# Graph network kernel: the attention column spread over the rows by four transposes, and all steps in a new order

### What does this kernel compute?

```python
def _L1_gnn_ref(hidden_state, adjacent_matrix, W, a):
    Wh = jnp.einsum('bsi,io->bso', hidden_state, W)
    Wh1 = Wh @ a[:OUT_F, :]
    Wh2 = Wh @ a[OUT_F:, :]
    e = Wh1 + jnp.swapaxes(Wh2, 1, 2)
    e = jax.nn.leaky_relu(e, negative_slope=ALPHA)
    attention = jnp.where(adjacent_matrix > 0.5, e, NEG_INF)
    attention = jax.nn.softmax(attention, axis=1)
    h_prime = jnp.einsum('bst,bto->bso', attention, Wh)
    return jax.nn.elu(h_prime)
...
x = _layernorm(x + _L0_gnn_ref(x, adj, ...), axis=-1)   # three graph convolutions
x = _layernorm(x + _L1_gnn_ref(x, adj, ...), axis=-1)   # attention
x = _layernorm(x + _L2_gnn_ref(x, adj, ...), axis=-1)   # mean over neighbours
x = _layernorm(x + _L3_gnn_ref(x, adj, ...), axis=-1)   # 8 heads, tanh(A * Xc Xp^T) Xp
```

### Which lines change?

Step `bc` no longer multiplies a matrix of ones with a diagonal tile `diag` (built by VectorE's step `dg` from the identity and `w1col`). It transposes, four times, one column of `w1col` repeated 128 times, into the four quarters of the same bank. Step `dg`, the tiles `ones` and `diag`, one memset at the start and one semaphore go. Besides, all lists of `ORDER` and the whole table `BANK` are replaced. The lists begin at another step of the same cycle, which lowers the number `ahead` of many steps by one without moving them; beyond that single steps have moved. Of the moves (numbers as in the list before): on GpSimd `mask3` goes from behind `xs0 xs1` to in front of `xs0 n4.0 n4.1 xs1`, `whole3` to in front of `mask0`, and `mask1` between `n2.0` and `n2.1`; on VectorE `m2` goes behind `u1 ag1 n3.1`, and `n2.1` behind `s2.0 s2.1`; on TensorE `ag0` goes in front of `aT0`, `ag1` in front of `aT1`, and `bc` in front of `A1`; on ScalarE `xs1` goes in front of `aT0`.

```diff
 ORDER = {
...
     "gpsimd": """
-        2.mask3 1.n3.0 1.n3.1 2.pL0 2.pL1 2.pL2 2.pL3 3.whole0 3.xb 3.whole1 3.whole2 3.mask0 3.mask1 2.n2.0
-        2.n2.1 2.af0 3.whole3 2.af1 3.mask2 3.n1.0 2.af2 3.n1.1 2.af3 1.n4.0 1.n4.1 4.xs0 4.xs1
+        1.af1 1.af2 2.n1.1 2.mask2 1.af3 2.mask3 3.xs0 0.n4.0 0.n4.1 3.xs1 1.n3.0 1.n3.1 2.pL0 2.pL1 2.pL2 2.pL3
+        3.whole0 3.xb 3.whole1 3.whole2 3.whole3 3.mask0 2.n2.0 3.mask1 2.n2.1 2.af0 3.n1.0
     """,
...
     "vector": """
-        1.Xc0 2.rdeg 3.s1.0 1.S0.0 1.S0.1 3.s1.1 2.y1 1.S1.0 1.S1.1 3.h1.0 2.er0 2.at0 1.S2.0 1.S2.1 2.n2.0
-        3.h1.1 2.er1 1.Xc1 1.S3.0 2.at1 1.S3.1 2.n2.1 3.s2.0 3.s2.1 1.S4.0 1.S4.1 3.a2.0 1.S5.0 1.S5.1 1.T0
-        2.zT0 1.S6.0 1.S6.1 3.n1.0 2.zT1 3.a2.1 1.S7.0 1.S7.1 3.n1.1 3.d0 2.G0 2.G1 1.T1 1.n4.0 3.d1 1.n4.1 2.u0
-        2.ag0 3.dg 2.n3.0 4.aT0 4.aT1 4.aT2 4.aT3 2.u1 3.m0 3.m1 2.ag1 3.m2 2.n3.1 4.g0.0 3.m3 4.g0.1 3.rs 2.vT0
-        2.vT1 3.wv0 3.wv1 2.Xl0 4.h0.0 4.h0.1 2.Xl1 3.y0
+        1.vT1 2.wv0 2.wv1 1.Xl0 3.h0.0 3.h0.1 1.Xl1 2.y0 1.Xc0 3.s1.0 1.S0.0 1.S0.1 3.s1.1 1.S1.0 1.S1.1 2.y1
+        1.S2.0 3.h1.0 1.S2.1 2.er0 2.at0 2.n2.0 3.h1.1 1.S3.0 1.Xc1 1.S3.1 2.er1 2.at1 3.s2.0 3.s2.1 2.n2.1
+        1.S4.0 1.S4.1 3.a2.0 3.n1.0 1.S5.0 1.S5.1 2.zT0 2.zT1 1.S6.0 1.S6.1 2.rdeg 3.a2.1 3.n1.1 1.S7.0 1.S7.1
+        3.d0 2.G0 2.G1 1.T0 1.T1 1.n4.0 1.n4.1 3.d1 2.u0 2.ag0 2.n3.0 4.aT0 4.aT1 4.aT2 4.aT3 3.m0 3.m1 2.u1
+        2.ag1 2.n3.1 3.m2 4.g0.0 3.m3 4.g0.1 2.vT0 3.rs
     """,
     "tensor": """
-        3.at0 2.Xc0 2.Xn0 2.Xn1 4.s1.0 4.s1.1 2.S0 3.at1 2.S1 4.a1.0 3.hp0 2.PV0 2.S2 4.a1.1 3.hp1 2.Xc1 2.PV1
-        2.S3 4.s2.0 4.s2.1 2.PV2 2.S4 2.PV3 4.a2.0 2.S5 3.zT0 2.T0 3.zT1 2.PV4 2.S6 4.a2.1 2.PV5 2.S7 3.G0 3.G1
-        2.PV6 2.PV7 3.A0 2.T1 5.aT0 5.aT1 3.ag0 3.ag1 5.aT2 5.aT3 3.A1 4.bc 5.a0.0 5.a0.1 3.vT0 3.vT1 5.w0.0
-        5.w0.1 3.Xp0 3.Xp1
+        1.S6 3.a2.1 1.PV5 1.S7 2.G0 2.G1 1.PV6 1.PV7 2.A0 1.T1 2.ag0 4.aT0 2.ag1 4.aT1 4.aT2 4.aT3 3.bc 2.A1
+        4.a0.0 4.a0.1 2.vT0 2.vT1 4.w0.0 4.w0.1 2.Xp0 2.Xp1 3.at0 2.Xc0 4.s1.0 2.Xn0 2.Xn1 4.s1.1 2.S0 3.at1
+        2.S1 4.a1.0 2.PV0 2.S2 3.hp0 4.a1.1 2.PV1 2.S3 2.Xc1 3.hp1 4.s2.0 4.s2.1 2.PV2 2.S4 4.a2.0 2.PV3 2.S5
+        3.zT0 2.T0 3.zT1 2.PV4
     """,
 }
...
 BANK = {
...
-    "bc": (4, (("dve_aT", 0, -1), ("dve_S", 15, 2),)),
...
+    "bc": (2, (("dve_S", 15, 2), ("dve_s1", 0, 0),)),
...
 }
...
-                elif name == "dg":
-
-                    dve.wait_ge(dve_d.sem, dve_d.at(b, 1))
-                    dve.wait_ge(zeroed, 5)
-                    dve.tensor_tensor(diag, ident[:].rearrange("p (o n) -> p o n", o=1).broadcast_to([P, T, P]),
-                                      w1col[:].rearrange("p (t o) -> p t o", o=1).broadcast_to([P, T, P]), ALU.mult)\
-                        .then_inc(dve_dg.sem, 1)
...
                 elif name == "bc":
 
-                    pe.wait_ge(dve_dg.sem, dve_dg.at(b, 0))
+                    pe.wait_ge(dve_d.sem, dve_d.at(b, 1))
                     free(name, b)
-                    pe.matmul(bank(name), ones[:], diag.rearrange("p t n -> p (t n)"), start=True, stop=True).then_inc(pe_bc.sem, 1)
+                    for t in tt:
+                        last = pe.transpose(bank(name)[:, t * P:(t + 1) * P], w1col[:, t:t + 1].broadcast_to([P, P]), ident[:])
+                    last.then_inc(pe_bc.sem, 1)
```

More of the change, by code:

```diff
@@ L20 @@
     "sync": """
-        3.LX 0.out 4.LA
+        0.out 4.LA 4.LX
     """,
     "gpsimd": """
-        2.mask3 1.n3.0 1.n3.1 2.pL0 2.pL1 2.pL2 2.pL3 3.whole0 3.xb 3.whole1 3.whole2 3.mask0 3.mask1 2.n2.0
-        2.n2.1 2.af0 3.whole3 2.af1 3.mask2 3.n1.0 2.af2 3.n1.1 2.af3 1.n4.0 1.n4.1 4.xs0 4.xs1
+        1.af1 1.af2 2.n1.1 2.mask2 1.af3 2.mask3 3.xs0 0.n4.0 0.n4.1 3.xs1 1.n3.0 1.n3.1 2.pL0 2.pL1 2.pL2 2.pL3
+        3.whole0 3.xb 3.whole1 3.whole2 3.whole3 3.mask0 2.n2.0 3.mask1 2.n2.1 2.af0 3.n1.0
@@ L26 @@
     """,
     "scalar": """
[L28 to L32, removed]
+        1.S0.1 3.r1.0 3.h1.0 1.S1.0 1.S1.1 2.er0 2.ex0 1.S2.0 1.S2.1 3.r1.1 3.h1.1 1.Xc1 2.er1 2.ex1 3.s2.0
@@ L33 @@
+        1.S3.0 3.s2.1 1.S3.1 1.S4.0 1.PV0 1.S4.1 2.zT0 2.zT1 1.S5.0 1.S5.1 1.S6.0 1.S6.1 3.deg 1.S7.0 1.S7.1
+        2.G0 2.G1 1.PV1 2.A0 4.xs0 4.xs1 4.aT0 4.aT1 4.aT2 4.aT3 3.z0 3.z1 2.A1 3.z2 3.e0 3.e1 3.p0 3.p1 4.g0.0
+        3.z3 3.e2 3.p2 4.g0.1 3.e3 2.vT0 2.vT1 3.p3 3.wv0 3.wv1 4.r0.0 4.r0.1 4.h0.0 2.Xp0 2.Xh0 2.Xp1 2.Xh1
+        4.h0.1 3.y0 2.Xc0 4.s1.0 2.Xn0 2.Xn1 4.s1.1 2.S0.0 3.y1
     """,
     "vector": """
-        1.Xc0 2.rdeg 3.s1.0 1.S0.0 1.S0.1 3.s1.1 2.y1 1.S1.0 1.S1.1 3.h1.0 2.er0 2.at0 1.S2.0 1.S2.1 2.n2.0
@@ L53 @@
 BANK = {
[L54 to L63, removed]
@@ L64 @@
-    "hp0": (0, (("dve_s1", 1, -1), ("dve_y", 0, 0),)),
+    "S6": (1, (("dve_S", 11, 0),)),
+    "a2.1": (5, (("dve_zT", 0, 1), ("dve_s1", 1, 0),)),
+    "S7": (0, (("dve_zT", 1, -1), ("dve_Xc", 1, 0),), (("dve_S", 13, 0),)),
+    "G0": (5, (("dve_a2", 1, -1), ("dve_zT", 0, 0),)),
+    "G1": (4, (("dve_S", 13, 1), ("dve_aT", 0, -1),)),
+    "A0": (3, (("dve_S", 15, 1), ("dve_y", 0, 0),)),
+    "T1": (5, (("dve_G", 0, -1), ("dve_S", 9, 0),)),
+    "ag0": (0, (("dve_S", 15, 1), ("dve_zT", 1, 0),)),
@@ new lines @@
+    "aT0": (4, (("dve_G", 1, 2), ("dve_aT", 0, 1),)),
+    "ag1": (6, (("dve_T", 0, 1), ("dve_at", 1, 0),)),
[4 rows of a table added]
+    "A1": (4, (("dve_aT", 0, -2), ("dve_G", 1, 0),)),
+    "a0.0": (3, (("dve_aT", 2, 0),)),
+    "a0.1": (6, (("dve_ag", 1, 2), ("dve_h1", 0, 1),)),
+    "vT0": (1, (("dve_aT", 3, -2), ("dve_S", 15, 1),)),
+    "vT1": (3, (("dve_g0", 0, -2), ("act_A", 0, 0),)),
+    "w0.0": (6, (("dve_g0", 1, 0),)),
+    "w0.1": (1, (("dve_vT", 0, 2), ("dve_aT", 3, 0),)),
+    "Xp0": (2, (("act_z", 3, -1), ("dve_S", 15, 1),)),
@@ new lines @@
+    "Xp1": (0, (("dve_aT", 1, -2), ("dve_ag", 0, 0),)),
+    "at0": (3, (("dve_vT", 1, 1), ("dve_g0", 0, -1),)),
+    "Xc0": (5, (("dve_T", 1, 1), ("dve_G", 0, 0),)),
+    "s1.0": (2, (("dve_Xl", 0, 2), ("act_z", 3, 1),)),
+    "Xn0": (6, (("dve_h0", 0, -2), ("dve_ag", 1, 0),)),
+    "Xn1": (0, (("dve_Xl", 1, 0),)),
+    "s1.1": (5, (("dve_Xc", 0, 2), ("dve_a2", 1, 1),)),
+    "S0": (1, (("dve_h0", 1, -2), ("dve_vT", 0, 0),), (("dve_s1", 0, -2), ("dve_Xl", 0, 0),), (("dve_y", 0, -1), ("dve_vT", 1, 0),), (("act_A", 1, 0),)),
@@ L65 @@
+    "at1": (0, (("act_Xn", 1, 1), ("dve_aT", 1, -1),)),
+    "S1": (1, (("dve_S", 1, 0),)),
+    "a1.0": (6, (("act_Xn", 0, 2), ("dve_h0", 0, 0),)),
     "PV0": (7, (("act_PV", 1, 1),)),
[L66 to L69, removed]
+    "S2": (2, (("dve_S", 3, 0),), (("dve_s1", 1, -2), ("dve_Xc", 0, 0),)),
+    "hp0": (0, (("dve_y", 1, 0),)),
@@ L70 @@
+    "a1.1": (1, (("dve_S", 3, 2), ("dve_h0", 1, 0),)),
     "S3": (2, (("dve_S", 5, 0),)),
+    "Xc1": (0, (("dve_at", 0, -1), ("act_Xn", 1, 0),)),
+    "hp1": (6, (("dve_h1", 0, -1), ("act_Xn", 0, 1),)),
     "s2.0": (1, (("dve_h1", 1, 0),)),
[L72 to L76, removed]
@@ L77 @@
-    "T0": (6, (("dve_at", 1, -1), ("act_Xn", 1, 0),)),
-    "zT1": (0, (("dve_a2", 0, -1), ("dve_Xc", 1, 1),)),
-    "PV1": (7, (("act_PV", 0, 0),)),
[L80 to L93, removed]
-    "bc": (4, (("dve_aT", 0, -1), ("dve_S", 15, 2),)),
-    "a0.0": (2, (("dve_aT", 2, 0),)),
-    "a0.1": (5, (("dve_aT", 1, 0),)),
@@ L97 @@
[L97 to L102, removed]
+    "s2.1": (0, (("dve_Xc", 1, 2), ("dve_at", 0, 1), ("dve_aT", 1, 0),)),
+    "S4": (3, (("dve_S", 7, 0),), (("dve_at", 1, -1), ("act_Xn", 0, 0),)),
+    "a2.0": (1, (("dve_s2", 0, 0),)),
+    "S5": (1, (("dve_a2", 0, -2), ("dve_S", 3, 0),), (("dve_S", 7, 0),), (("dve_S", 9, 0),)),
@@ L103 @@
+    "zT0": (5, (("dve_S", 9, 1), ("dve_s1", 1, -1),)),
+    "T0": (6, (("dve_S", 9, 0),)),
+    "zT1": (0, (("dve_s2", 1, -1), ("dve_Xc", 1, 1),)),
+    "PV1": (7, (("act_PV", 0, 0),)),
 }
@@ L165, in build @@
         el = sb("el", [P, 2, N])
-        diag = el[:, 1, :].rearrange("p (t n) -> p t n", t=T)
         zH, zL = sb("zH", [P, K, N], f32r), sb("zL", [P, K, N], f32r)
@@ L187, in build @@
         wrow = sb("wrow", [P, 2, F])
-        ident, ones = sb("ident", [P, P]), sb("ones", [P, P])
+        ident = sb("ident", [P, P])
         bias1, bias2, biasp = sb("bias1", [P, K]), sb("bias2", [P, K]), sb("biasp", [P, K])
@@ L244, in build @@
         dve_mv = {i: signal(f"dve_mv{i}", 2) for i in "1234"}
-        dve_d, dve_dg = signal("dve_d", 2), signal("dve_dg", 1)
+        dve_d = signal("dve_d", 2)
         dve_m, dve_rs, dve_wv = (signal(f"dve_{n}", m) for n, m in (("m", 4), ("rs", 1), ("wv", 2)))
@@ L329, in _ @@
             pool.memset(mhalf[:], -0.5).then_inc(zeroed, 1)
-            pool.memset(ones[:], 1.0).then_inc(zeroed, 1)
-            pool.wait_ge(zeroed, 4)
+            pool.wait_ge(zeroed, 3)
             pool.affine_select(out=ident[:], in_=ident[:], compare_op=ALU.not_equal, fill=1.0, base=0,
@@ L965, in step @@
                     prepare(name)
-            pe.wait_ge(zeroed, 5)
+            pe.wait_ge(zeroed, 4)
```

### Where does the old version spend its time?

How to read it: one execution, slowest core, us unless ns; L and a number is a source line. 1 busy time by engine, 2 the same in 40 slices (tenths; PEclk the granted TensorE clock), 3 DMA queues, 4 the chain that set the end, 5 groups by cost and what they waited for, 6 DMA issues and landing times.

```text
span 1298.9 us, 23190 instructions
## 1 busy us (share of the span) xinstructions
PE 1193.1 (92%) x8470; PEld 913.9 (70%) x8470; DVE 982.2 (76%) x1940; ACT 830.5 (64%) x1409; POOL 747.9 (58%) x953
## 2 busy tenths in 40 slices
PE   6688999999999999999999999999999999996854
PEld 5568778777777777777776867777777777774531
DVE  3457788887878788787878878787878878785744
ACT  2254777676676777676577767667676766756534
POOL 5147565684756566574656658475556757563311
PEclk9989999999999999999999999999999999997868
DMA  4101001020201011010101102020100102000000
GB/s 111 49 1 50 1 34 34 1 66 1 66 1 50 17 34 33 1 66 2 49 18 34 33 2 66 1 66 1 50 17 13 54 2 66 2 1 17 1 17 17
DMA packets 30768, 37.05 MB, mean 29 GB/s; under 512 B 4672, under 2 KB 22208, under 8 KB 30656
## 3 DMA queue, kind: packets, MB, share of 16 engines
q1 hardware_dynamic: 30656, 35.56, 8.7%
HBM read 27.17 MB, written 8.39 MB: 27 GB/s over the span
## 4 chain that ended last, share of the span: by engine, by line
PE 70%; POOL 18%; DVE 5%; issue 4%; ACT 1%; DMA 1%; POOLq 0%; SPq 0%; DVEq 0%; ACTq 0%
PE PS L800 47%; PE PS L954 9%; PE PS L941 9%; POOL x L347 6%; POOL rstd L342 4%; PE PS L817 3%; POOL sL L357 3%; POOL mask L374 2%; POOL veps L339 1%; POOL nmean L340 1%; DVE attn L744 1%; PE PS L962 1%; DVE stats L602 1%; PE PS L928 1%; DVE x L750 1%
## 5 line engine op out<-in xcount | busy, mean ns | idle before, releaser
L744 DVE TENSOR_TENSOR attn<-PS,adjF 128x1024 f32<-128x1024 f32 x256 | 302.3, 1218 | 38.2 <-PE PS L941 37.8
L538 ACT ACTIVATE attn<-attn 128x1024 f32<-128x1024 f32 x256 | 263.6, 1055 | 96.4 <-DVE attn L744 94.9
L369 POOL TENSOR_TENSOR mask<-adjH,adjL 128x512 f32<-128x512 f32 x64 | 82.2, 1298 | 189.6 <-PE PS L800 189.5
L339 POOL TENSOR_SCALAR veps<-mv 128x2 f32<-128x2 f32 x128 | 32.5, 254 | 234.4 <-DVE mv L606 226.2
L347 POOL TENSOR_SCALAR x<-x,nmean,rstd 128x256 f32<-128x256 f32 x256 | 142.4, 564 | 23.8 <-POOL rstd L342 23.8
L954 PE MATMUL PS<-attn,A 128*32 128x512 f32 x1024 | 135.8, 613 | 3.8 <-ACT attn L538 3.5
L598 DVE TENSOR_TENSOR xTL<-PS,xTH 128x512 fp32r<-128x512 f32 x96 | 65.7, 685 | 91.4 <-ACT xTH L454 63.2
L374 POOL TENSOR_SCALAR mask<-mask 128x512 f32<-128x512 f32 x64 | 124.5, 1946 | 5.6
L800 PE MATMUL PS<-adjH,sH 128*128 128x512 f32 x256 | 106.4, 416 | 9.5 <-DVE adjL L598 8.1
L386 POOL TENSOR_TENSOR adjF<-adjH,adjL 128x512 f32<-128x512 f32 x64 | 82.8, 1294 | 54.4 <-DVE attn L744 54.4
L800 PE MATMUL PS<-adjL,sH 128*128 128x512 f32 x256 | 101.4, 396 | 0.0
(11 more groups left out here) (149 smaller groups left out, 3748.3 us busy)
## 6 DMA issues: line engine op xcount, KB each, us to landing
adjN<-in_adj SPq DMA_DIRECT2D x16, 1024.0 KB, 5.5
x<-in_x SPq DMA_DIRECT2D x16, 512.0 KB, 3.9
out<-x SPq DMA_DIRECT2D x16, 512.0 KB, 2.9
raw<-in_L_gnn_W SPq DMA_DIRECT2D x4, 256.0 KB, 6.9
raw<-in_L_gnn_W SPq DMA_DIRECT2D x1, 512.0 KB, 4.8
raw<-in_L_gnn_Wp SPq DMA_DIRECT2D x2, 128.0 KB, 5.1
bias<-in_L_gnn_b SPq DMA_DIRECT2D x1, 128.0 KB, 4.4
raw<-in_L_gnn_C SPq DMA_DIRECT2D x8, 4.0 KB, 1.6
```

The lines of the kernel that those rows point to most:

```text
L369: pool.tensor_tensor(mask[:, m, :], f32(adjH[p][:, m, :]), f32(adjL[p][:, m, :]), ALU.add)\
L538: act.activation(a[:], a[:], ACT.Tanh).then_inc(act_S.sem, 1)
L744: dve.tensor_tensor(attn[(2 * i + j) % 4][:], PS[:, first:first + 2, :], adjF[:, m:m + 1, :].broadcast_to([P, 2, N]), ALU.mult).then_inc(d ...
```

### How fast was the old version?

| what | value |
|---|---|
| time, median of 3 runs | 1292.81 us (1292.68 to 1299.21) |
| profiled execution: its own time / its span | 1301.05 us / 1298.9 us |
| PE (TensorE matmul) busy | 1193.1 us, 92% of the span |
| DVE (VectorE) busy | 982.2 us, 76% |
| ACT (ScalarE) busy | 830.5 us, 64% |
| POOL (GpSimd) busy | 747.9 us, 58% |
| chain that ended last, by engine | PE 70%, POOL 18%, DVE 5%, issue 4% |
| mean granted TensorE clock | 0.971 of full speed |
| step `bc`, line 876, start in two successive graphs | 650.75 us and about 74 us later (last one at 724.9 to 725.3 us) |

### What did the forecast say?

The prediction took TensorE to set the pace, busy 293.48 of 300 us. From 1292.8 us it took 7 us of work and 13 us of waiting, added 4 us of new waits: 1277 us, range 1264 to 1289 us.

### Faster or slower?

Change in run time: +0.95%.

The changed kernel takes 1306.5 us (median of 7 runs) against 1296.8 us before (7 runs): the ratio is 1.0095 with a 95% interval of 1.0074 to 1.0115, so it is slower by about 10 us. Its profiled execution took 1306.18 us, span 1304.4 us. The profiled execution of before (1301.05 us) was a rather long one, 4.3 us above its kernel's median, so the two traces lie only 5.5 us apart.

The account below looks back on a forecast made before the run.

Parts of the forecast that it names:

- Step 1: TensorE's spreading step: four transposes instead of two passes save about 0.45 us a turn, 7 us in 16 turns.
- Step 2: TensorE's wait for GpSimd's layer norm: mask step moved ahead, two thirds go, 0.8 us a turn, 13 us in all.
- Step 3: GpSimd's list, `xs0` moved ahead of `n4`: the prediction gave it no term and no size.
- Step 4: GpSimd's step durations: taken from the old trace, such as 1.95 us for the mask step, with no slowdown term.
- Step 5: Second norm's later moments and mask step between its halves: TensorE waits about 1.6 us a turn, about 1300 us; slower 0.05.
- the small waits: TensorE's waits: 4 us of new ones from the second layer norm's later moments; the adjacency wait of 4.8 us stays.

### Why was the prediction wrong?

The forecast was 1277 us, faster by 16 us; measured were 1306.5 us against 1296.8 us, slower by 10 us.

**The main cause.** TensorE waits once a turn for GpSimd's layer norm `n3`, and the change made `n3` end later instead of sooner: the norm now stands still 1.8 us for a store that other steps had covered, and its own steps run slower beside VectorE's. In the kernel before, a turn of 74.2 us falls into two parts at two steps of TensorE: `T1`, the last transposes of layer four, and `vT`, the transposes of `x3`. Between them runs a chain on GpSimd (layer norm `n4`, the low part of the next `x` in the steps `xs0` and `xs1`, a mask step, and layer norm `n3`, which writes `x3`) that takes 17.7 us and ends 1.2 us after TensorE is ready. So in this stretch GpSimd sets the pace. The change made this stretch 0.55 us longer in the mean (18.36 us instead of 17.80 us), which is 6.6 of the 10.0 us that twelve turns got longer.

Two things made the chain long. First, `n4` was put behind `xs0`, and only one short step was left between `n4` and `n3`, so that `n3` stood still 1.8 us or more for the store of the old `x3`. With this store sent and waited for in two halves the changed kernel took 1285.8 us; with `n4` alone put ahead of `xs0` it took 1290.4 us. Second, VectorE's mask steps now fall on the steps of `n3`, and a GpSimd step that reads SBUF was seen to stand still until such a VectorE step was done (0.78 us instead of 0.23 us); with one of these VectorE steps cut to 8 columns the changed kernel took 1300.1 us. So the store's wait taken away gave back 21 us, `n4` put first 16 us, and the shortened mask step 6 us, each by itself, of the 1306.5 us.

The other 3.4 us lie in the rest of the turn. This rest takes 56.4 us in both kernels and in all the experiments on the changed one, except in a turn in which TensorE's granted clock fell. Behind the wait before `vT` the clock fell to its lower level (1.2 GHz) for 3.41 us in three of twelve turns of the changed kernel and in one of twelve before, and such a turn is 1.6 us longer. The four drops came behind waits of 1.9 to 2.2 us; the usual wait before the change was 1.19 us, and none came behind it, but most of the waits of about 2 us had no drop behind them either. In the profiled executions of the three kernels in which the changed one was made faster there is no drop in these turns, so a part of what they gave back is the clock's. That the longer wait causes the drops is likely and not isolated.

**Step 1, less work on TensorE: the work was right, its worth was wrong.** The prediction read from 293.5 us of busy time in 300 us that TensorE sets the pace, so that 0.45 us less of work would make each turn 0.45 us shorter, 7 us in all. The kernel before with the spreading step alone changed had 0.46 us less of busy time a turn, the work that was forecast, but its turns stayed at 74.1 to 74.2 us. The whole kernel took 1295.1 us against 1297.0 us (ratio 0.9982, 0.9967 to 0.9997), not 7 us less. The step lies in the stretch in which TensorE waits anyway: the product behind it waited 0.44 us for the low part of the adjacency before and 0.86 us with the shorter step, and `T1` to `vT` took 17.74 us in both. A busy share of 98% doesn't say that every piece of work sets the time. Both waits of TensorE that the profile named, 1.2 and 0.4 us a turn, end behind the spreading step in the same stretch, and that should have struck out the 7 us.

**Step 2, the mask step out of the way: right removal, no gain.** The prediction said that `n3` queues behind a mask step of 1.95 us and that two thirds of TensorE's wait of 1.2 us would go with it, 13 us. The mask step went, and `n3` started only 0.3 us earlier. The prediction had not asked what else `n3` needs: the tile `x3` that it writes is being stored. From the end of `n4` to the landing of the store pass 3.0 us (724.80 to 727.83 us), and before the change the two `xs` steps (2.55 us) and the mask step (1.95 us) hid it completely. The mask step was covering a transfer. The draining of the kernel before shows the wait: where the `xs` steps are gone and the mask step alone stands between `n4` and `n3`, the store holds `n3` 1.0 us, and in the last turn, where nothing stands between them, 3.0 us:

```profile
1168.48 1.94 POOL L374 TENSOR_SCALAR mask<-mask 128x512 f32<-128x512 f32 x1
1171.41 0.23 POOL L339 TENSOR_SCALAR veps<-mv 128x2 f32<-128x2 f32 x1 [1.00 <-DMA out<-x]
...
1238.47 0.23 POOL L339 TENSOR_SCALAR veps<-mv 128x2 f32<-128x2 f32 x1 [3.01 <-DMA out<-x]
```

The same step also counted on VectorE's last moments for `n3` coming 1.3 us sooner. They came 0.8 us sooner (14.1 instead of 14.9 us after `T1`), and it was of no use: GpSimd reached the second half of `n3` only at 15.2 us in both kernels.

**Step 3, `xs0` ahead of `n4`: not looked at.** It delays `n4`, and with it the store, by 1.3 us. The move stands in the diff, and the sum had no term for it. With this swap undone the kernel took 1290.4 us; that is 6 us faster than before the change, and so 13 us short of the forecast even then.

**Step 4, the speed of GpSimd's steps: taken as constant.** The sum used durations of the old trace for steps that now run beside other work. In the changed kernel `n3` takes 6.0 us instead of 5.2 us, as VectorE's mask steps, which read two tiles in SBUF, fall on it. With GpSimd's old list beside all the other new orders the kernel took 1311.5 us, and the stretch from `T1` to `vT` took 18.8 us instead of 17.7 us, although it held the same steps in the same order and no wait for the store: the other new orders cost GpSimd about 1.1 us there. The rows put it down to VectorE's order, as the slowed steps lie beside VectorE's mask steps; that order was not put back alone.

**Step 5, the way to the other side: near in time, wrong in mechanism.** It named about 1300 us, through a new wait of about 1.6 us a turn behind the later moments of the second norm. No such wait came: in the steady turns the transposes behind that norm start without idle time. The lost time came at `vT`, so that the nearness of 1300 us to the measured 1306.5 us is luck. Of the small waits, the one for the low part of the adjacency, said to stay at 4.8 us, went away, and one of 3.3 us in nine turns for the low part of `x` came.

### What carries over to other kernels?

Cut the turn of a software pipeline at the waits of the busiest engine, and ask for every stretch between two of them which chain ends last there. Work that is saved within a stretch that ends in a wait is worth nothing as long as the wait takes it up, however busy the engine is on average: here 0.46 us less work a turn left the turn at 74.2 us. Before a step is moved away from in front of a waiting one, look for a transfer or buffer that it was covering; and where GpSimd lies on the chain, look at what VectorE runs beside it before taking durations from the old trace. Look at the turns one by one too: a mean of twelve turns, or a busy time over them, mixes the wait with the turns in which the granted clock fell.

### What did the runs show of the hardware?

A GpSimd step that reads SBUF stood still beside VectorE's mask step (a sum and minimum over two float32 tiles in SBUF): `veps` on 128x2 elements took 0.78 us instead of 0.23 us and ended 0.09 us after the VectorE step (731.69 and 731.60 us in the changed kernel). It also works the other way: in the kernel with `n4` put first, VectorE's first mask step began while GpSimd ran the `xs` steps and took 1.23 us instead of 0.68 us:

```profile
715.97 1.23 DVE L653 CUSTOM_DVE_ANT_0 E<-E,mask 128x512 f32<-128x512 f32 x1
...
717.13 0.68 DVE L653 CUSTOM_DVE_ANT_0 E<-E,mask 128x512 f32<-128x512 f32 x1
```

VectorE's `xTL` step, which reads one operand from PSUM, did no such thing. In the changed kernel a pair of GpSimd's `x` steps began at 732.86 us beside this one, which ended at 733.23 us, and took its usual 1.10 us:

```profile
732.54 0.69 DVE L596 TENSOR_TENSOR xTL<-PS,xTH 128x512 fp32r<-128x512 f32 x1 [0.94 <-ACT xTH L433]
732.86 1.10 POOL L345 TENSOR_SCALAR x<-x,nmean,rstd 128x256 f32<-128x256 f32 x2 [0.18 <-POOL rstd L340]
```

The Trainium skill, page "SBUF — State Buffer", section "SBUF: two separate sides", says that VectorE and GpSimd share a pair of ports under an exclusive lock, which a VectorE operation with two SBUF inputs takes against a GpSimd operation that reads SBUF, and that the one that started second blocks until the other is done. The traces agree: the stall ends with the other's step (731.69 us beside 731.60 us), either engine can be the one that waits (0.78 us for GpSimd's step, 1.23 us for VectorE's), and the step with one PSUM operand doesn't block (1.10 us beside it).

Four transposes of a column repeated 128 times by a stride of zero take 0.60 us together, as long as four of ordinary tiles; the product with the diagonal tile, which they replaced, took 1.02 us.

TensorE's granted clock stood at the lower level for 3.41 us behind a wait of about 2 us in some turns, and a product of 512 columns took 0.63 us there instead of 0.39 us; the turn got 1.6 us longer.
